# Four row buffers instead of two in a Mamba-and-experts layer kernel, with its side work sorted anew and one more state weighed by GpSimd

## Chip, cores and metric

One Trainium2 chip, all 8 cores in one launch, no exchange between them. The metric is the device time in microseconds of the slowest core. Engines: TensorE (PE, its weight loads PEld), VectorE (DVE), ScalarE (ACT), GpSimd (POOL), and SyncE (SP), which issues transfers.

## What is computed

The input x is 2 sequences of 2048 tokens with 256 channels. A layer norm, a selective state-space block with 16 states per channel, a residual, a second layer norm, a block of 8 experts (2 chosen per token, hidden size 352) with a shared expert, and a second residual:

```python
xc = silu(causal_conv4(layernorm(x)) + conv_b)
delta = softplus(xc @ Wd.T + bd);  Bm = xc @ Wb.T;  Cm = xc @ Wc.T
A = -exp(log_a)
h = exp(A * dt) * h + dt * xt * bt        # for each token, 256 x 16 states
y = sum over states of h * ct
x = x + (y * sigmoid(layernorm(x) @ Wg.T + bg)) @ Wo.T + bo
x = x + routed_experts(layernorm(x)) + shared_expert(layernorm(x))
```

## The kernel before

**Split over cores.** Each core owns 512 tokens of one sequence and gets the up to 1536 tokens before them in reversed order, padded with zeros where there are fewer. So there are four chunks of 512 tokens: chunk 0 is "near", chunks 1 and 2 are "far", chunk 3 is "own". For near and far tokens only the state at the start of the own tokens is wanted. It is a sum over tokens of exp(A x running sum of delta) times input, and needs no scan. For own tokens a real scan is made.

**Units.** The main work is a list of 64 units, `units`: 16 near (state n, both halves of the channels), 32 far (state n, half h), 16 own (state n). Unit q runs through four engines:
- ACT (`decay`, L883 and L887) makes exp(negA x R), R being the running sum of delta.
- The input of the state, u x B row, is made by one of three: by TensorE (`make_input`, L1475) as a product of turned u (`uT`) with a diagonal matrix of B values, into PSUM; by GpSimd (L683, L686) or by DVE (L1136, L1139) as a product with the B row, into SBUF. `PE_INPUT` and `DVE_INPUT` say which states are whose; the rest is GpSimd's.
- DVE (`reduce`, L1147 near, L1150 far) multiplies the two and adds up over the tokens; for own units `scan` (L1165) runs the recurrence.
- For own units the state is then weighed with the C row (`weigh`: GpSimd L694 for the states in `POOL_C`, DVE L1179 for the others) and TensorE adds it up in PSUM (`sum_state`: L1509 turns GpSimd's, L1514 adds DVE's). After GpSimd's last state the sum is copied by ACT (L918), turned back (L1523), and completed by DVE's states; `gate_states` (L1213) then reads it.

**Buffers.** Whichever of decay and input is not made by TensorE or meant for PSUM lies in `ring`, 5 places in SBUF: for unit q one waits until q - 5 is used. The other lies in one of three PSUM slots (`slot_of`). A B row is broadcast from DRAM over the 128 partitions by `load_row` (L585) into one of two buffers `Bb[:, g % ROWS]`; load g waits until all inputs made from load g - 2 exist. Diagonals are made by GpSimd (L645) or ACT (L863, L861), the states in `DIAG_ACT`. For the states in `SCALED` ACT scales uT itself, and TensorE only turns the result (8 products instead of 8 with their weights each, half as long).

**Side work.** What makes chunks ready runs in between: statistics, normalise (`norm`), turn by TensorE (`turn`, copied by ACT L758 or DVE L1043), convolution (DVE L1004 and L1007, or TensorE L1385 for the pairs in `PE_CONV`), silu (ACT L764, L767, another function table: each change costs an ACT_TABLE_LOAD), `z` (TensorE L1394, L1396), softplus (ACT L774, L776), `delta` (DVE L1022), `R` (DVE L1038 or L1035), `u` (GpSimd L659), the B and C rows `br` (TensorE L1406, copied to `bcT` by ACT L784 or DVE L1054, then stored), `bt` (L1336, copied to `BT`), `ut` (L1336, copied to `uT`). z(c, h), br, bt and ut share PSUM banks 0 and 1, and each waits until the one before it in its bank has been read (`place_free`).

**What sets the order.** Each engine works through its own list in program order. `STEPS` says, by engine, ahead of which unit which piece of side work stands: ("soft", 2, 0) in list "act" under 13 is softplus of chunk 2, half 0, ahead of unit 13's decay. Filler products (`fill`, L1529, nothing is read of them) stand where `START_FILL`, `OWN_FILL`, `JOB_FILL` (in `warm`: behind the wait for the bank, ahead of the job's wait for its data) and `INPUT_FILL` put them. `DIAG_AHEAD` and `ACT_AHEAD` say how many units ahead a diagonal is made, `POOL_LAG` how far GpSimd weighs behind the unit count.

Of the kernel before, what the change touches and what calls it, by code (L numbers as in the profile page):

```python
# [54 lines left out]
R_Z = ((0, 0), (0, 1))  # L55
# [17 lines left out]
        18: [("conv", 3, 0)],
        19: [("conv", 3, 1)],
        24: [("gate", 3, 0)],
        26: [("gate", 3, 1), ("z", 3, 0)],
# [4 lines left out]
    "act": {
        0: [("std", 0, 0), ("norm", 0, 0), ("decays", 0, 0), ("std", 1, 0), ("turn", 0, 0), ("std", 2, 0), ("silu", 0, 0),
            ("silu", 0, 1), ("bias", 0, 0), ("turn", 1, 0), ("soft", 0, 0), ("std", 3, 0), ("soft", 0, 1), ("norm", 2, 0),
            ("norm", 2, 1)],
        1: [("turn", 2, 0)],
        2: [("silu", 1, 0), ("silu", 1, 1), ("bt", 0, 0)],
        4: [("soft", 1, 0)],
        5: [("std", 4, 0)],
        6: [("silu", 2, 0), ("silu", 2, 1)],
        7: [("soft", 1, 1)],  # L90
        8: [("norm", 3, 1), ("br", 1, 0)],
        9: [("ut", 1, 0)],
        13: [("soft", 2, 0), ("soft", 2, 1)],
        14: [("br", 2, 0), ("bt", 2, 0)],
        23: [("silu", 3, 0), ("silu", 3, 1)],
        24: [("gate", 3, 0)],
        26: [("gate", 3, 1), ("soft", 3, 0)],
        30: [("soft", 3, 1)],
        34: [("sigm", 3, 0)],
        35: [("br", 3, 0)],  # L100
        44: [("bt", 3, 0)],
        46: [("ut", 3, 0)],
    },
    "dve": {
        0: [("stats", 0, 0), ("shift", 0, 0), ("norm", 0, 1), ("stats", 1, 0), ("bias", 0, 0), ("shift", 1, 0),
            ("norm", 1, 0), ("stats", 2, 0), ("head", 1, 0), ("shift", 2, 0), ("conv", 0, 0), ("norm", 1, 1),
            ("stats", 3, 0), ("delta", 0, 0), ("shift", 3, 0), ("R", 0, 0), ("delta", 0, 1), ("br", 0, 0), ("R", 0, 1),
            ("conv", 1, 0)],
        1: [("ut", 0, 0)],
        2: [("stats", 4, 0), ("conv", 2, 0)],  # L110
        3: [("halo", 3, 0), ("delta", 1, 0)],
        5: [("R", 1, 0), ("const", 0, 0)],
        6: [("shift", 4, 0), ("delta", 1, 1)],
        8: [("R", 1, 1)],
        9: [("bt", 1, 0)],
        11: [("delta", 2, 0)],
        12: [("delta", 2, 1)],
        14: [("R", 2, 0), ("norm", 3, 0), ("R", 2, 1), ("ut", 2, 0)],
        15: [("turn", 3, 0)],
        25: [("delta", 3, 0)],  # L120
        29: [("delta", 3, 1)],
    },
# [1611 lines left out]
```

## Time and profile before

| | |
|---|---|
| Median of 3 runs | 219.49 us (218.61 to 220.84) |
| Profiled execution | 221.37 us, span of the slowest core (1) 219.6 us |
| Spans of the cores | 214.6 to 219.6 us |
| Busy on core 1 | TensorE 191.9 (87%), DVE 177.0 (81%), ACT 165.6 (75%), GpSimd 108.2 (49%) |

In the profile a line of the timeline gives start and length in us, engine, line of the kernel, operation, what is written from what, the count that is merged in the line, and in brackets how long the engine was idle before it and what ended that. A fp32 product of TensorE counts as two records. On core 1 the near units run from about 31 to 77 us, the far ones to 130.4, the own ones to about 172, and the experts to the end.

### The profile page before, as it was taken

The numbers are of one execution on the slowest core, as the hardware profiler recorded it, in microseconds if no ns is written. First come the engines' busy times: TensorE is split into PE (matmuls) and PEld (weight loads), VectorE is DVE, ScalarE is ACT, GpSimd is POOL, SyncE is SP. The second block draws the span as 40 slices with busy tenths as digits, with TensorE's granted clock in tenths as the row PEclk, the third lists the DMA queues.
The fourth block names the chain that finished last, engine by engine and source line by source line (L and its number), as shares of the span: only waits on it lengthen the run. The fifth ranks groups of instructions, "written<-read, shape, count | busy, mean of one in ns | idle before, by whom it ended". The sixth has DMA issues, their size and how long they took to land.

```text
span 219.6 us, 3571 instructions; the slowest of 8 cores (214.6 to 219.6 us)
## 1 busy us (share of the span) xinstructions
PE 191.9 (87%) x1164; PEld 138.7 (63%) x1164; DVE 177.0 (81%) x353; ACT 165.6 (75%) x282; POOL 108.2 (49%) x71
## 2 busy tenths in 40 slices
PE   8989787968997996869989997999968869999993
PEld 2443344525854942366689877999956648866672
DVE  2895588999989985959889789999989655378883
ACT  2568899788976988769998499999994044398860
POOL 1121219275942098099999977999990000000000
PEclk9999999979999999999999999999999999999999
DMA  4928151999697522634333880586200000000003
GB/s 140 270 81 142 31 124 38 127 164 160 93 246 114 157 34 95 128 68 95 97 110 51 118 309 3 104 107 126 54 0 0 0 3 0 0 0 3 1 0 96
DMA packets 9442, 19.17 MB, mean 87 GB/s; under 512 B 1232, under 2 KB 3792, under 8 KB 9424
## 3 DMA queue, kind: packets, MB, share of 16 engines
q1 hardware_dynamic: 7552, 15.25, 31.0%
q0 software_dynamic: 1152, 3.15, 9.2%
q10 hardware_dynamic: 720, 0.55, 0.9%
q8 instruction: 9, 0.15, 0.3%
q14 instruction: 9, 0.07, 0.1%
HBM read 21.31 MB, written 0.79 MB: 101 GB/s over the span
## 4 chain that ended last, share of the span: by engine, by line
PE 53%; DVE 14%; issue 11%; DMA 8%; ACT 6%; POOL 5%; DVEq 0%; ACTq 0%; POOLq 0%; SPq 0%
PE banks L1475 18%; PE banks L1396 5%; PE banks L1618 5%; DMA Bb<-bc_far 4%; PE banks L1631 4%; PE banks L1509 4%; DVE ring L1150 3%; PE banks L1336 3%; PE banks L1608 3%; PE banks L1406 3%; PE banks L1601 2%; PE banks L1514 2%; POOL ring L683 2%; DMA xin<-x 2%; DVE xin L1165 2%
## 5 line engine op out<-in xcount | busy, mean ns | idle before, releaser
L1475 PE MATMUL banks<-diag,uT 128*128 128x128 f32 x512 | 62.0, 278 | 5.1 <-DVE ring L1150 4.4
L1475 PEld LDWEIGHTS banks<-diag,uT 128*128 128x128 f32 x512 | 59.7, 193 | 10.6 <-DVE ring L1150 7.8
L1150 DVE SCALAR_TENSOR_TENSOR ring<-banks,ring 128x1024 f32<-128x1024 f32 x32 | 38.0, 1221 | 9.4 <-POOL ring L683 6.4
L683 POOL TENSOR_TENSOR ring<-u,Bb 128x1024 f32<-128x1024 f32 x14 | 32.9, 2377 | 15.1 <-DMA Bb<-bc_far 9.3
L1165 DVE TENSOR_TENSOR_SCAN xin<-ring,h_first,banks 128x512 f32<-128x512 f32 (+1 forms) x20 | 23.1, 1206 | 0.9 <-ACT ring L887 0.6
L883 ACT ACTIVATE banks<-R,negA 128x1024 f32<-128x1024 f32 x16 | 17.7, 1115 | 5.6 <-DVE ring L1150 4.5
L1147 DVE SCALAR_TENSOR_TENSOR ring<-banks,ring 128x512 f32<-128x512 f32 x32 | 20.5, 682 | 1.0 <-POOL ring L686 0.6
L887 ACT ACTIVATE ring<-delta_own,negA 128x512 f32<-128x512 f32 x28 | 18.4, 708 | 0.0
L883 ACT ACTIVATE ring<-R,negA 128x1024 f32<-128x1024 f32 x16 | 17.3, 1137 | 0.0
L1396 PE MATMUL banks<-xc,wf 128*128 128x512 f32 x32 | 17.1, 661 | 0.0
L659 POOL TENSOR_TENSOR u<-delta,xc 128x512 f32<-128x512 f32 x6 | 7.6, 1269 | 18.3 <-DVE delta L1022 18.3
L645 POOL TENSOR_SCALAR_AFFINE_SELECT diag<-BT 128x1024 f32<-128x1024 f32 (+1 forms) x13 | 12.4, 961 | 7.6 <-ACT BT L793 7.5
L694 POOL TENSOR_TENSOR xn<-xin,xc 128x1024 f32<-128x1024 f32 x6 | 14.2, 2373 | 3.4 <-DVE xin L1165 3.1
L1314 DVE SCALAR_TENSOR_TENSOR u<-banks,share,u 128x256 f32<-128x256 f32 x30 | 13.0, 476 | 3.6 <-PE banks L1631 2.1
L863 ACT ACTIVATE diag<-ident,BT 128x128 f32<-128x128 f32 x48 | 15.1, 387 | 0.0
L940 ACT ACTIVATE xc<-banks 128x1024 bf16<-128x1024 f32 (+1 forms) x16 | 12.1, 807 | 2.1 <-PE banks L1618 2.1
L887 ACT ACTIVATE banks<-R,negA 128x512 f32<-128x512 f32 x18 | 11.6, 678 | 1.9 <-DVE ring L1147 1.2
L1529 PE MATMUL banks<-still 128*128 128x512 bf16 x42 | 12.0, 449 | 1.1 <-DVE still L959 1.1
L1385 PE MATMUL banks<-xpT,gate 128*128 128x512 f32 x24 | 10.9, 598 | 1.7 <-DVE xpT L1047 1.2
L1618 PE MATMUL banks<-xc,wuT 128*128 128x512 bf16 (+1 forms) x54 | 11.8, 355 | 0.0
L1631 PE MATMUL banks<-wdT,uT 128*128 128x256 bf16 x96 | 11.8, 273 | 0.0
L686 POOL TENSOR_TENSOR ring<-u,Bb 128x1024 f32<-128x1024 f32 x5 | 11.8, 2363 | 0.0
(167 smaller groups left out, 364.6 us busy)
## 6 DMA issues: line engine op xcount, KB each, us to landing
Bb<-bc_far SPq DMA_DIRECT2D x8, 512.0 KB, 5.0
xc<-bc_own SPq DMA_DIRECT2D x12, 256.0 KB, 6.6
wuT<-w_up POOLq DMA_DIRECT2D x4, 384.0 KB, 9.4
wdT<-w_down POOLq DMA_DIRECT2D x4, 384.0 KB, 10.9
Bb<-bc_near SPq DMA_DIRECT2D x3, 512.0 KB, 7.8
xin<-x SPq DMA_DIRECT2D x2, 512.0 KB, 9.3
more_c<-bc_own SPq DMA_DIRECT2D x4, 256.0 KB, 6.4
xpT<-w_tail SPq DMA_DIRECT2D x1, 776.0 KB, 7.8
```

What stands on the lines that cost most here:

```text
L683: g.tensor_tensor(sum_in_sbuf(q), u[:, h, a:b], row, ALU.mult).then_inc(input_pool, 1)
L694: g.tensor_tensor(weighed(n), state(n), c_row(n).unsqueeze(1).broadcast_to([P, DH, CH]), ALU.mult).then_inc(weighted_p, 1)
L863: last = s.activation(diag[:, d % DIAGS, k * P:(k + 1) * P], ident[:], ACT.Copy, scale=BT[:, a // P + k, n:n + 1])
L883: last = s.activation(dst, R[:, h, a:b], ACT.Exp, scale=negA[:, h, n:n + 1])
L887: last = s.activation(both(dst)[:, i], src, ACT.Exp, scale=negA[:, i, n:n + 1])
L1147: last = v.scalar_tensor_tensor(out=both(drop)[:, i], in0=both(keep)[:, i], scalar=1.0, in1=both(drop)[:, i], op0=ALU.mult, op1=ALU.mult, ...
L1150: last = v.scalar_tensor_tensor(out=drop, in0=keep, scalar=1.0, in1=drop, op0=ALU.mult, op1=ALU.mult, accum_out=acc[:, 1, h, n:n + 1])
L1165: last = v.tensor_tensor_scan(state(n)[:, h, part], both(dec)[:, h, part], both(inp)[:, h, part], first, ALU.mult, ALU.add)
L1396: last = t.matmul(result("z", c, o), WdT[:, h, o * P:(o + 1) * P], xc[:, c, h], start=False, stop=(h == DH - 1))
L1475: last = t.matmul(sum_in_psum(q)[:, col:col + P], uT[:, a // P + k, i * P:(i + 1) * P], diag[:, d % DIAGS, k * P:(k + 1) * P], start=True, ...
L1618: last = t.matmul(up_bank(j)[:, part], wuT[:, e, h, j * P:(j + 1) * P], xb[:, h, part], start=(h == 0), stop=(h == DH - 1))
L1631: last = t.matmul(down_tile(e, k), hq[:, e % 2, j, k * P:(k + 1) * P], wdT[:, e, j, :], start=(j == 0 and k == told[0]), stop=False, skip_ ...
```

## The change

1. **Four row buffers.** `ROWS` is 4. Near and far rows use four buffers: `Bb[:, 0]`, `Bb[:, 1]`, and the places of chunks 1 and 2 of x in `xin`, which are free when these chunks are normalised (there `load_row` waits for that). Each load takes the buffer that has been used least recently; the own rows take one of the first two.
2. **Who makes what.** Near state 6 goes from TensorE to GpSimd, near 11 and 15 from DVE to GpSimd, near 7 and 8 from GpSimd to DVE. Diagonals: near 3 and 14 by ACT (before 4 and 6 and far 0), own 2 by ACT, own 13 by GpSimd. Only own 14 and 15 are scaled by ACT (before 11 to 15).
3. **GpSimd weighs 14 states** instead of 13. State 13 is now turned and added before the copy and the turning back.
4. **Order.** `STEPS` is sorted anew. Fillers: 10 ahead of turning chunk 2, 13 ahead of turning chunk 3, 5 ahead of z(1,1) and of gate(3,1), 3 ahead of z(3,1), 1 or 2 in some other places, 6 instead of 7 ahead of conv(1,1). `INPUT_FILL` names inputs 6, 48 and 50; only unit 50's is made by TensorE. Of the expert weights (four pairs of experts, up and down) both of pair 2 and of pair 3 are loaded in the far stage.

```diff
-ROWS = 2
+ROWS = 4
-SCALED = {'near': (), 'own': (11, 12, 13, 14, 15)}
+SCALED = {'near': (), 'own': (13, 14, 15)}
-POOL_C = (0, 1, 2, 3, 4, 5, 6, 7, 8, 9, 10, 11, 12)
-DIAG_AHEAD = 2
-SUM_LAG, WEIGH_LAG, POOL_LAG = 3, 1, 1
+POOL_C = (0, 1, 2, 3, 4, 5, 6, 7, 8, 9, 10, 11, 12, 13)
+DIAG_AHEAD = 1
+SUM_LAG, WEIGH_LAG, POOL_LAG = 3, 1, 3
-JOB_FILL = {('conv', 1, 1): 7}
-INPUT_FILL = {}
+JOB_FILL = {('conv', 1, 1): 6, ('turn', 2, 0): 10, ('z', 2, 0): 2, ('br', 3, 0): 1, ('turn', 3, 0): 13, ('conv', 2, 1): 2, ('bt', 0, 0): 1, ('z', 1, 1): 5, ('gate', 3, 1): 5, ('z', 3, 1): 3}
+INPUT_FILL = {6: 2, 48: 13, 50: 2}
...
-        8: [("norm", 3, 1), ("br", 1, 0)],
+        15: [("norm", 3, 0), ("ut", 2, 0)],
+        16: [("norm", 3, 1)],
+        18: [("turn", 3, 0)],
...
-        Bb = sb("Bb", [P, ROWS, UNIT])
+        Bb = sb("Bb", [P, 2, UNIT])
...
+        row_buffer = []
+        for part, n, count in loads:
+            free = range(2 if part == "own" else ROWS)
+            row_buffer.append(min(free, key=lambda i: max([g for g, j in enumerate(row_buffer) if j == i], default=i - ROWS)))
+
+        def rows_in(i):
+
+            return Bb[:, i] if i < 2 else xin[:, i - 1].rearrange("p k d -> p (k d)")
+
+        def loads_before(g):
+            return [i for i in range(g) if row_buffer[i] == row_buffer[g]]
...
-                if g >= ROWS:
-                    before, first, rows_before = loads[g - ROWS]
+                if loads_before(g):
+                    before, first, rows_before = loads[loads_before(g)[-1]]
...
+                if row_buffer[g] >= 2 and not loads_before(g):
+                    for j in range(2):
+                        sp.wait_ge(normed[row_buffer[g] - 1][j], len(tiles_in(row_buffer[g] - 1, j)[0]))
...
+            if not turned_back:
+                for j in range(2):
+                    turn_states(j)
```

ACT, around the two silus of chunk 2 (`xc<-u_own` is half 0, `xc<-banks` half 1; `banks<-R` and `ring<-R` are decays, `spl` softplus of chunk 1, half 0 above and half 1 below). Before:

```order
L863 ACTIVATE diag<-ident,BT 128x128 x4
L887 ACTIVATE banks<-R,negA 128x512 x2
L767 ACT_TABLE_LOAD
L767 ACTIVATE xc<-u_own 128x512
L764 ACTIVATE xc<-banks,small_s 128x512
L731 ACT_TABLE_LOAD
L887 ACTIVATE ring<-R,negA 128x512 x2
L774 ACTIVATE spl<-banks 128x512
```

After:

```order
L763 ACTIVATE rstd<-lnv 128x4
L789 ACT_TABLE_LOAD
L789 ACTIVATE xc<-u_own 128x512
L753 ACT_TABLE_LOAD
L909 ACTIVATE banks<-R,negA 128x512 x2
L786 ACT_TABLE_LOAD
L786 ACTIVATE xc<-banks,small_s 128x512
L753 ACT_TABLE_LOAD
L909 ACTIVATE banks<-R,negA 128x512 x2
L796 ACTIVATE spl<-banks 128x512
```

Unit 5's decay now stands between the two silus, with a table load on either side.

TensorE, from the B rows of chunk 2 (32x512) to the convolution of chunk 3 (`xoT,gate`); `bcT` is BT's turn, `u` uT's, `xn` the turning of chunk 3, `still` fillers, `diag,uT` inputs. Before:

```order
L1406 MATMUL banks<-xc,wf 32x512 x2
L1336 MATMUL banks<-ident,bcT 128x32 x4
L1336 MATMUL banks<-ident,u 128x128 x8
L1475 MATMUL banks<-diag,uT 128x128 x8
L1336 MATMUL banks<-ident,xn 128x128 x8
L1475 MATMUL banks<-diag,uT 128x128 x16
L1385 MATMUL banks<-xoT,gate 128x512 x8
```

After:

```order
L1428 MATMUL banks<-xc,wf 32x512 x2
L1497 MATMUL banks<-diag,uT 128x128 x8
L1358 MATMUL banks<-ident,bcT 128x32 x4
L1358 MATMUL banks<-ident,u 128x128 x8
L1551 MATMUL banks<-still 128x512 x13
L1358 MATMUL banks<-ident,xn 128x128 x8
L1497 MATMUL banks<-diag,uT 128x128 x16
L1407 MATMUL banks<-xoT,gate 128x512 x8
```

The input of state 14 now comes before the two turns, and 13 fillers before chunk 3's turning; the first far inputs (x16) follow that turning as before.

ACT at the same place, from the copy of chunk 2's B rows on (`xn` normalises two tiles of chunk 3, `uT` and `xoT` are copies that were DVE's). After:

```order
L806 ACTIVATE bcT<-banks,small_s 32x512
L909 ACTIVATE ring<-R,negA 128x512 x2
L771 ACTIVATE xn<-xin,shift,rstd 128x256 x2
L819 COPY uT<-banks 128x1024
L909 ACTIVATE banks<-R,negA 128x512 x2
L771 ACTIVATE xn<-xin,shift,rstd 128x256 x2
L905 ACTIVATE ring<-R,negA 128x1024 x2
L780 COPY xoT<-banks 128x2x512
```

Before, ACT had only BT's copy, decays and diagonals there; two of the tiles were normalised by ACT 16 us earlier and two by DVE.

## Rows read from the trace of the kernel before

**Rows 1.** Spans and mean granted TensorE clock, two of the cores.
```profile
core 1: 219.6 us, clock 0.992
...
core 3: 214.6 us, clock 0.992
```

**Rows 2.** Timeline of GpSimd, core 1: start, length in us, instruction, idle before.
```profile
45.95 2.36 POOL L686 TENSOR_TENSOR ring<-u,Bb 128x1024 f32<-128x1024 f32 x1
...
76.79 9.33 POOL L683 TENSOR_TENSOR ring<-u,Bb 128x1024 f32<-128x1024 f32 x4 [9.25 <-DMA Bb<-bc_far]
86.06 1.10 POOL L645 TENSOR_SCALAR_AFFINE_SELECT diag<-BT 128x1024 f32<-128x1024 f32 x1
92.96 4.69 POOL L683 TENSOR_TENSOR ring<-u,Bb 128x1024 f32<-128x1024 f32 x2 [5.80 <-DVE ring L1150]
...
125.60 4.71 POOL L686 TENSOR_TENSOR ring<-u_own,Bb 128x1024 f32<-128x1024 f32 x2
```

**Rows 3.** Timeline of GpSimd, core 3, the same place.
```profile
74.38 9.36 POOL L683 TENSOR_TENSOR ring<-u,Bb 128x1024 f32<-128x1024 f32 x4 [6.96 <-DMA Bb<-bc_far]
...
87.81 2.36 POOL L683 TENSOR_TENSOR ring<-u,Bb 128x1024 f32<-128x1024 f32 x1 [2.04 <-DMA Bb<-bc_far]
```

**Rows 4.** The chain that ended last, core 1: start, us, what.
```profile
71.49 5.08 DMA Bb<-bc_far
```

**Rows 5.** Timeline of TensorE, core 1.
```profile
46.41 3.26 PE L1396 MATMUL banks<-xc,wf 128*128 128x512 f32 x4
...
66.23 1.90 PE L1406 MATMUL banks<-xc,wf 128*32 128x512 f32 x4 [0.29 <-DVE delta L1022]
...
72.86 1.06 PE L1336 MATMUL banks<-ident,xn 128*128 128x128 f32 x8 [0.23 <-DVE uT L1063]
73.76 3.74 PE L1475 MATMUL banks<-diag,uT 128*128 128x128 f32 x32
...
86.09 3.70 PE L1435 MATMUL banks<-xoT,WgT 128*128 128x512 f32 x8 [1.72 <-ACT xc L764]
...
96.72 2.05 PE L1475 MATMUL banks<-diag,uT 128*128 128x128 f32 x16 [1.81 <-DVE ring L1150]
...
115.85 7.41 PE L1475 MATMUL banks<-diag,uT 128*128 128x128 f32 x64 [1.39 <-DVE ring L1150]
...
128.63 1.90 PE L1529 MATMUL banks<-still 128*128 128x512 bf16 x8
```

**Rows 6.** Timeline of ACT, core 1.
```profile
22.37 2.06 ACT L749 ACTIVATE xn<-xin,shift,rstd 128x256 f32<-128x256 f32 x4
...
45.37 0.67 ACT L764 ACTIVATE xc<-banks,small_s 128x512 f32<-128x512 f32 x1
46.05 1.28 ACT L731 ACT_TABLE_LOAD   x1
...
68.18 0.68 ACT L784 ACTIVATE bcT<-banks,small_s 32x512 f32<-32x512 f32 x1 [1.49 <-PE banks L1406]
```

**Rows 7.** Timeline of DVE, core 1.
```profile
23.10 0.73 DVE L1054 TENSOR_SCALAR bcT<-banks,small_s 32x512 f32<-32x512 f32 x1
...
46.50 2.90 DVE L1038 TENSOR_TENSOR_SCAN R<-one,R,delta 128x512 f32<-128x512 f32 x1
...
71.56 1.19 DVE L1063 COPY uT<-banks 128x1024 f32<-128x1024 f32 x1
```

**Rows 8.** TensorE by stretches, cores 1, 6: us, busy, granted clock, DMA share, GB/s.
```profile
46.00:48.00 2.00, 1.91 (x4) 0.74 1.01 163
48.00:50.00 2.00, 2.00 (x5) 0.50 1.08 183
...
36.00:40.00 4.00, 4.00 (x14) 0.68 0.38 70
```

**Rows 9.** The chain that ended last, end of the own states.
```profile
167.47 1.13 DVE xn L1179
...
168.64 3.73 PE banks L1514 x16
```

More of the change, by code:

```diff
@@ L70 @@
         13: [("z", 2, 1)],
-        14: [("br", 2, 0), ("bt", 2, 0), ("ut", 2, 0)],
+        14: [("br", 2, 0)],
+        15: [("bt", 2, 0), ("ut", 2, 0)],
         16: [("turn", 3, 0)],
[L73 to L76, printed above, removed]
+        19: [("conv", 3, 0)],
+        20: [("conv", 3, 1)],
+        22: [("gate", 3, 0)],
+        24: [("gate", 3, 1)],
+        26: [("z", 3, 0)],
         29: [("z", 3, 1)],
-        32: [("br", 3, 0)],
@@ L79 @@
-        44: [("bt", 3, 0), ("ut", 3, 0)],
+        33: [("br", 3, 0)],
+        42: [("bt", 3, 0)],
+        44: [("ut", 3, 0)],
     },
     "act": {
-        0: [("std", 0, 0), ("norm", 0, 0), ("decays", 0, 0), ("std", 1, 0), ("turn", 0, 0), ("std", 2, 0), ("silu", 0, 0),
-            ("silu", 0, 1), ("bias", 0, 0), ("turn", 1, 0), ("soft", 0, 0), ("std", 3, 0), ("soft", 0, 1), ("norm", 2, 0),
-            ("norm", 2, 1)],
+        0: [("std", 0, 0), ("std", 1, 0), ("norm", 0, 0), ("norm", 1, 0), ("turn", 0, 0), ("decays", 0, 0), ("std", 2, 0),
+            ("silu", 0, 0), ("bias", 0, 0), ("silu", 0, 1), ("turn", 1, 0), ("soft", 0, 0), ("soft", 0, 1), ("std", 3, 0),
+            ("br", 0, 0), ("norm", 2, 1), ("norm", 2, 0)],
@@ L85 @@
         1: [("turn", 2, 0)],
[L86 to L89, printed above, removed]
+        2: [("bt", 0, 0), ("silu", 1, 0), ("silu", 1, 1)],
+        5: [("soft", 1, 0), ("std", 4, 0), ("silu", 2, 0)],
+        6: [("silu", 2, 1)],
         7: [("soft", 1, 1)],
-        8: [("norm", 3, 1), ("br", 1, 0)],
+        8: [("br", 1, 0)],
         9: [("ut", 1, 0)],
+        10: [("bt", 1, 0)],
@@ L103 @@
+        31: [("soft", 3, 1)],
+        36: [("sigm", 3, 0)],
+        41: [("br", 3, 0)],
+        43: [("bt", 3, 0)],
+        48: [("ut", 3, 0)],
     },
     "dve": {
[L105 to L108, printed above, removed]
+        0: [("stats", 0, 0), ("stats", 1, 0), ("shift", 0, 0), ("bias", 0, 0), ("norm", 0, 1), ("shift", 1, 0),
+            ("stats", 2, 0), ("head", 1, 0), ("shift", 2, 0), ("conv", 0, 0), ("norm", 1, 1), ("stats", 3, 0),
+            ("delta", 0, 0), ("R", 0, 0), ("shift", 3, 0), ("delta", 0, 1), ("R", 0, 1), ("stats", 4, 0), ("conv", 1, 0)],
@@ L109 @@
         1: [("ut", 0, 0)],
[L110 to L121, printed above, removed]
+        2: [("conv", 2, 0)],
@@ L122 @@
+        4: [("delta", 1, 0)],
+        7: [("delta", 1, 1), ("R", 1, 0)],
+        11: [("halo", 3, 0)],
+        12: [("R", 1, 1), ("delta", 2, 0), ("shift", 4, 0), ("delta", 2, 1)],
+        13: [("u", 2, 1)],
+        14: [("bt", 2, 0), ("R", 2, 0), ("R", 2, 1)],
+        16: [("const", 0, 0)],
+        28: [("delta", 3, 0)],
+        30: [("delta", 3, 1)],
+        35: [("u", 3, 1)],
     },
     "pool": {
-        0: [("up", 0, 0), ("down", 0, 0), ("u", 0, 0)],
-        1: [("u", 0, 1)],
-        3: [("up", 0, 1), ("down", 0, 1), ("u", 1, 0)],
```

59 lines of the change are left out of this document (30 added, 29 removed).

## The prediction

> **What bounds the kernel now.** I read the spans of the cores first: core 1 is the slowest with 219.6 us, core 3 the fastest with 214.6 [rows 1]. The reader should see the same program spread by 5.0 us at the same clock. Then GpSimd's timeline in the far stage, on both. GpSimd waits 9.25 us for its first far row on core 1, makes four inputs (9.33), one diagonal (1.10), and then stands still for 5.80 before the input of state 4 [rows 2]; core 3 stands still for only 2.04 there, and its row says for what: the transfer of the row [rows 3]. The row of state 4 may be asked for only when state 2's is used up, since there are two buffers, and a far row lands 5.08 us after its issue [rows 4]. Core 3's first far input also comes 76.79 - 74.38 = 2.41 earlier. 2.41 + 3.76 = 6.2 us, against a difference of 5.0 in the spans: what the cores differ by is row transfers.
>
> Next TensorE's timeline on core 1, since whatever is faster than the rows ends there [rows 5]. It turns chunk 3 at 72.86, starts the far inputs at 73.76 and goes on to the fillers ahead of the own states at 128.5. In these 54.7 us it has six waits, the first 1.72, the longest 1.81, the last but one 1.39, together 6.45; 48.3 are work. So when the rows cost nothing, the far stage still takes TensorE about 50.
>
> Last, what leads up to 72.86: silu of chunk 2's second half (ACT, 45.37) frees the bank for z(1,1), delta's product for chunk 1, whose long part starts at 46.41; then come softplus, delta, u, and in TensorE's order z(2,0), z(2,1), and after softplus and delta the B rows of chunk 2 at 66.23, their copy by ACT at 68.18, the store, the far rows [rows 5, 6].
>
> **The change, part by part.** All times below are the schedule of core 1 redone with the durations of its rows and the new order.
>
> *Before the near units.* ACT now copies the B rows of chunk 0 (0.68 like the copy of chunk 2's [rows 6]; DVE took 0.73 from 23.10 on [rows 7]) ahead of normalising chunk 2 (22.37, 2.06 long). It can start only when TensorE's product is there, at 23.05 or so, and the normalising ends at 25.8 instead of 24.4. TensorE puts 10 filler products (1.90 / 8 = 0.24 each, from the eight ahead of the own states [rows 5]) ahead of turning that chunk: 24.3 to 26.65, turned at 27.5. ACT's copy ends at 28.55 against 27.3: +1.25. In return DVE's statistics of chunk 4 (1.8) fall into its idle time; nothing waits for them.
>
> *Near units.* DVE gives away the uT copy of chunk 2 (1.19 [rows 7]), an equally large copy of turned chunk 3, and two tiles of chunk 3's normalising (0.7), and takes one u (0.6): about 2.5 less, and 1.8 less for the statistics; it is no longer what is late. ACT takes these three (about 3.0), gives back two near diagonals' worth (2.5), and now separates the two silus of chunk 2 by a decay, which costs two more table loads of 1.28 [rows 6]. From 28.55: decay 1.25, BT 0.25, table and two silus 3.3 (with waits for both convolutions), diagonal 1.2, table 1.3, decays 3.7, softplus 1.2, std 0.5, then table, silu, table, decay, table, silu 6.4. That makes 47.5 where the trace has 46.05: +1.45, with ACT never idle.
>
> z(1,1) gets 5 fillers behind exactly this wait: 1.2. In the trace z(1,1) itself ran long, 3.26 for four records that take 1.98 elsewhere, since TensorE, after 2.2 us of idling, was granted 0.74 of its clock from 46 to 48 and 0.50, the lower of its levels, from 48 to 50 [rows 5, 8]. With full clock the fillers and z take 1.2 + 2.3 = 3.5, as long as now (49.66 before, 51.1 after): the chain stays +1.45. With the half clock on them it is +3.1. I take full clock and keep the other end for the range. The input of state 6 leaves TensorE (-2.4), but behind z(1,1) TensorE waits for delta and u, so this gives nothing.
>
> From there the intervals are those of before: z(2) gets 2 fillers (0.47), so z(2,1) ends at 66.1 (64.1), delta at 68.1, B rows at 68.3 to 70.2, copied at 70.9 (68.88): +2.0.
>
> *Into the far stage.* Now TensorE makes the input of state 14 before the BT turn (72.1), then BT (72.5), ut(2) (73.8, waits for DVE's copy). ACT copies uT to 74.9, then decays of unit 15, then two tiles of chunk 3 until 77.2; both halves of that chunk are now ACT's (1.08 each), after the last near units, where one half was done at 52. TensorE meanwhile makes 13 fillers (3.05) from 74.9 on, so it turns chunk 3 at 78.0, against 72.86: +5.1. Far inputs start at 78.9, against 73.76.
>
> *Far stage.* The four row buffers remove GpSimd's wait (-5.8 on core 1, -2.0 on core 3), DVE's 1.4 for its own row, and, through the slots, TensorE's first four waits (4.7 together). Expert weights at units 24, 31 and 36 cost GpSimd 4 issues of about 0.6. GpSimd's own sum is 14 inputs (32.9), 7 diagonals (7.7), one u (1.3), issues (2.5), two own inputs (4.7): 49 us from 76.6, so 125.6 where the trace has 130.3 [rows 2]. It is no longer late. TensorE is: 78.9 + 48.3 of work + 9 fillers (5, 3 and 1: 2.1) + the 1.4 that input 40 waits for unit 37's slot [rows 5] + 0.45 for the slot of the last pair = 131.2, against 128.5. The last reduction and the first state's carry need 1.5: the own states start at 132.7 where they started at 130.6: **+2.1**. Fillers before a unit that isn't made by TensorE (numbers 6 and 48 of the table) are never issued, and cost nothing.
>
> *Own states.* GpSimd weighs 14 states instead of 13. Now DVE weighs state 13 at 167.47 and TensorE needs 16 records, 3.73, before the gate at 172.47 [rows 9]; that is 41.8 behind 130.64. After: GpSimd starts 2.6 behind the stage's start, 14 x 2.36 + one diagonal 0.65 + 0.4 = 36.7; TensorE turns the state (0.9), ACT copies (1.1, two parts), the copies are turned back (0.5 behind the second), the first halves of 14 and 15 take 1.87: 41.2. **-0.6**. Three states (11, 12, 13), no longer scaled ahead by ACT, cost TensorE 0.9 more each unscaled; by 2.66 a state against DVE's 2.41 it gets level with DVE just at state 12, so up to 0.5 may be lost. Cost from both sides: -1.3 (ACT is 1.3 earlier at the end) to +0.6.
>
> *Sum.* +2.1 - 0.6 = +1.5 on a span of 219.6: 221.1. The profiled execution took 221.37, 1.8 more than its span, and is itself 1.9 above the median of the runs shown, 219.49. On the median: 221.0. The spread of the cores should nearly vanish, for none waits for rows.
>
> At one place a rule of the Trainium skill bears on a step. DVE's running sum at 46.50 took 2.90 where another took 1.27 [rows 7]; GpSimd had begun a product at 45.95, and 48.3 + 1.2 = 49.4 is just where DVE's ends [rows 7, 2]. "SBUF — State Buffer", section "Who interferes with whom", says that a DVE instruction with two SBUF inputs and a GpSimd one that reads SBUF lock each other out; the trace agrees. By that rule the last running sum of chunk 2, now next to the input of state 15, ends 1.3 later; with TensorE late the sum above stays, in the faster rival it takes 1.3 from the gain.
>
> **The rivals.**
> 1. *Far stage not delayed (faster).* If TensorE's extra fillers and ACT's extra work lie in time that is free, far inputs start as now, 73.76 + 48.3 + 2.1 + 1.85 = 126.0, own states at 127.5: -3.1 - 0.6 = 215.8. For it: DVE is relieved by over 4 us, and it had next to no idle time in the near units. Against it: the chain into 66.23 goes by ACT and TensorE [rows 5, 6], and ACT gets longer.
> 2. *Half clock on the 5 fillers (slower).* TensorE idles 1.9 us before them, against 2.2 now. If the clock is at half there, the chain into the far rows and into TensorE is 1.7 later: 222.7. It decides from the point where fillers and z(1,1) together take over 4.5 us. "TensorE: Matmul & The Clock Gate", "What's actually happening", says that activity releases the throttle; by that rule the added fillers could also prevent the half clock, which is what the forecast has. The same view shows the low clock at this place on seven cores, core 6 earlier, between 36 and 40; none was free of it [rows 8].
> 3. *GpSimd is what ends the own states.* Its 14th state comes when DVE has nothing left but waits, and any delay of it delays the gate: with 1.2 more (half a product) the own part is +0.6: 222.2.
>
> **How the numbers follow.** Forecast 0.42 (219.3 to 222.8), rival 1 0.26, rival 2 0.24, rival 3 0.08. A measurement tells about 1% from no change, 2.2 us: under 217.3 is faster, over 221.7 slower. Forecast: 0.28 same, 0.14 slower. Rival 1: 0.24 faster, 0.02 same. Rival 2: 0.06 same, 0.18 slower. Rival 3: half and half. Sum: 0.24 faster, 0.40 same, 0.36 slower. The range goes from just above rival 1's value, 216.0, to a little above rival 2's, 223.5.
>
> **What would show it.** Right: GpSimd without a wait over 1 us between its first far input and its last; silu of chunk 2's second half at about 47; TensorE turns chunk 3 near 78 and then has under 2.5 us of idle time until the own states, which start near 132.7; the cores within 2 us. Wrong: chunk 3 turned before 75, TensorE idle again for over 4 us in the far stage (then GpSimd or DVE is late), or a gate less than 40.5 or more than 42.5 behind the start of the own states.

## The result: 239.5 us, 8.7 per cent slower

The changed kernel takes 239.46 us in the median (238.01 to 242.08, 5 runs) against 219.49; the ratio is 1.087 with a 95% interval of 1.079 to 1.095. The forecast was 221.0, with a range of 216.0 to 223.5. A median is over all runs unless it is said to be of the counted ones, those in which no die was disturbed, which alone go into the ratios and which of the changed kernel are two of five (238.7).

The spans of the cores in the profiled execution, which answer to [rows 1]:

```profile
core 1: 236.2 us, clock 0.957
core 2: 227.8 us, clock 0.985
core 3: 236.0 us, clock 0.949
```

The spread has not vanished, it went from 5.0 to 8.4 us, and it goes with the clock: eight cores run one program, and those that were granted less of TensorE's clock end later. Which core is best changes from run to run: core 2 ends between 227.8 and 240.3. So there are two questions: what all cores lose, core 2 included, and what the others lose on top.

**Core 2, the best.** TensorE's timeline, which answers to [rows 5]:

```profile
48.30 1.26 PE L1551 MATMUL banks<-still 128*128 128x512 bf16 x5 [1.42 <-ACT xc L786]
...
68.74 1.90 PE L1428 MATMUL banks<-xc,wf 128*32 128x512 f32 x4 [0.28 <-DVE delta L1044]
...
75.66 2.99 PE L1551 MATMUL banks<-still 128*128 128x512 bf16 x13 [1.19 <-ACT uT L819]
78.49 1.03 PE L1358 MATMUL banks<-ident,xn 128*128 128x128 f32 x8
79.36 3.74 PE L1497 MATMUL banks<-diag,uT 128*128 128x128 f32 x32
```

B rows at 68.7, chunk 3 turned at 78.5, far inputs at 79.4: the forecast had 68.3, 78.0 and 78.9. Up to here the best core does what the prediction said, 5 us of delay. The other cores turn chunk 3 between 80.4 and 87.0.

**What every core loses in the far stage.** GpSimd's timeline on core 1, with [rows 2] as its counterpart, and VectorE's at the same place (L1049 is u(3,1), own delta times xc; L1172 a reduction):

```profile
121.16 2.38 POOL L705 TENSOR_TENSOR ring<-u,Bb 128x1024 f32<-128x1024 f32 x1
123.48 1.10 POOL L667 TENSOR_SCALAR_AFFINE_SELECT diag<-BT 128x1024 f32<-128x1024 f32 x1
124.53 2.34 POOL L705 TENSOR_TENSOR ring<-u,Bb 128x1024 f32<-128x1024 f32 x1
126.83 1.54 POOL L667 TENSOR_SCALAR_AFFINE_SELECT diag<-BT 128x1024 f32<-128x1024 f32 x1
133.33 2.36 POOL L705 TENSOR_TENSOR ring<-u,Bb 128x1024 f32<-128x1024 f32 x1 [4.95 <-DVE ring L1172]
```
```profile
74.41 0.69 DVE L1049 TENSOR_TENSOR u<-delta,xc 128x512 f32<-128x512 f32 x1
...
121.19 6.24 DVE L1049 TENSOR_TENSOR u_own<-delta_own,xc 128x512 f32<-128x512 f32 x1
```

The same line and shape takes 0.69 us at 74.41, with no GpSimd instruction near, and 6.24 at 121.19. It started 0.03 behind a GpSimd product, and it was held through that product, the diagonal and the next product; it ended in the second diagonal, which was stretched to 1.54. On all eight cores it takes 6.1 to 6.3. The four row buffers are not what holds it: with two in the changed kernel it is held 7.2 to 8.3 us on all cores (experiment 3), and in the kernel before GpSimd had no gap on core 1 either from 92.96 to the end of the last row of [rows 2]. What is new is that VectorE has this product at all. TensorE waits for the reductions queued behind it (timeline, then its stretches: us, busy, granted clock, DMA share, GB/s; core 1):

```profile
130.92 5.89 PE L1497 MATMUL banks<-diag,uT 128*128 128x128 f32 x32 [5.62 <-DVE ring L1172]
```
```profile
122.00:126.00 4.00, 3.30 (x30) 1.00 0.69 133
126.00:130.00 4.00, 0.00 (x0) 0.80 0.00 0
130.00:134.00 4.00, 3.08 (x14) 0.50 0.07 16
```

After 5.6 us without work TensorE gets the lower of its two levels, 1.2 GHz, and 32 records that take 3.84 elsewhere take 5.89. So one product of 0.7 us costs its holding, 5.6, and 2 us of clock. TensorE's wait is 5.5 to 5.7 us on all eight cores.

"SBUF — State Buffer", section "Who interferes with whom", in the Trainium skill says that of a two-input VectorE instruction and a GpSimd one that reads SBUF, the one that issues later blocks until the other is done. The kind of instruction agrees with the trace; the size does not: by the rule u(3,1) would wait for one product of 2.38, and it waited through three instructions.

**What the other cores lose in the front.** VectorE's convolution of chunk 1 on cores 3 and 2, and GpSimd's on core 3:

```profile
29.26 6.84 DVE L1029 SCALAR_TENSOR_TENSOR u_own<-xpT,small_s,u_own 128x512 f32<-128x512 f32 x3
```
```profile
30.14 2.33 DVE L1029 SCALAR_TENSOR_TENSOR u_own<-xpT,small_s,u_own 128x512 f32<-128x512 f32 x3
```
```profile
29.26 2.35 POOL L708 TENSOR_TENSOR ring<-u,Bb 128x1024 f32<-128x1024 f32 x1 [3.93 <-DMA Bb<-bc_near]
...
32.16 2.35 POOL L708 TENSOR_TENSOR ring<-u,Bb 128x1024 f32<-128x1024 f32 x1
```

Before, GpSimd's first near input stood behind a diagonal that waited for BT(0), and began at 32.1 us or later on every core. The change gives that diagonal to ACT; on cores 0, 3 and 5 the row lands early, GpSimd runs beside the convolution and holds it (4.3, 6.8 and 6.4 us). The half clock near 38 us came on seven cores, though. On cores 1 and 6 the convolution was free and VectorE's near input behind it was held (3.4 us each); on cores 4 and 7 nothing was held and that input waited for its row, on core 7 like this:

```profile
34.16 1.22 DVE L1161 TENSOR_TENSOR ring<-u,Bb 128x1024 f32<-128x1024 f32 x1 [1.80 <-DMA Bb<-bc_near]
```

TensorE then, on core 3 and on core 2:

```profile
32.00:36.00 4.00, 0.26 (x1) 1.00 0.77 141
36.00:40.00 4.00, 1.94 (x8) 0.53 0.98 172
40.00:44.00 4.00, 3.30 (x5) 0.50 1.12 184
```
```profile
32.00:36.00 4.00, 2.20 (x11) 1.00 1.09 191
36.00:40.00 4.00, 3.47 (x17) 1.00 0.84 172
```

A core that loses time here works on at half clock, and comes to the next waits at another time: core 3 has a second such stretch from 60 to 66, core 1 at 56 to 60 and again at 80 to 84; cores 4 and 6 have a second between 54 and 60, core 4 a third from 78 to 82. Before, each core had one stretch, near 48 us or (core 6) near 36.

**Own states.** From h_first (the state at the start of the own tokens) to the gate 41.95 us on core 1, 42.05 before.

### The profile page after: what moved, and what is told of

It is laid out like the page before. It is cut to its first block, busy times and chain, and to the rows that moved or that the text cites. A ratio compares the mean times of both kernels' runs of the same rounds, so it can differ in the third digit from the quotient of the medians.

```text
span 236.2 us, 3664 instructions; the slowest of 8 cores (227.8 to 236.2 us)
## 1 busy us (share of the span) xinstructions
PE 207.2 (88%) x1215; PEld 145.6 (62%) x1215; DVE 186.9 (79%) x348; ACT 169.1 (72%) x282; POOL 116.5 (49%) x71
## 4 chain that ended last, share of the span: by engine, by line
PE 67%; DVE 15%; issue 7%; ACT 4%; DMA 2%; POOLq 1%; POOL 1%; DVEq 0%; SPq 0%
PE banks L1497 25%; PE banks L1418 6%; PE banks L1531 5%; PE banks L1643 4%; PE banks L1551 4%; PE banks L1656 4%; PE banks L1428 4%; DVE ring L1158 3%; PE banks L1358 3%; DVE ring L1172 3%; PE banks L1633 2%; DMA xin<-x 2%; PE banks L1626 2%; DVE u_own L1029 2%; PE banks L1585 2%
## 5 line engine op out<-in xcount | busy, mean ns | idle before, releaser
L1497 PE MATMUL banks<-diag,uT 128*128 128x128 f32 x544 | 67.8, 282 | 8.5 <-DVE ring L1172 8.5
L1497 PEld LDWEIGHTS banks<-diag,uT 128*128 128x128 f32 x544 | 65.4, 198 | 13.8 <-DVE ring L1172 10.6
L1172 DVE SCALAR_TENSOR_TENSOR ring<-banks,ring 128x1024 f32<-128x1024 f32 x32 | 37.8, 1220 | 7.8 <-PE banks L1497 7.8
L1551 PE MATMUL banks<-still 128*128 128x512 bf16 x85 | 24.5, 435 | 3.0 <-ACT uT L819 1.2
L705 POOL TENSOR_TENSOR ring<-u,xin 128x1024 f32<-128x1024 f32 x8 | 18.8, 2363 | 7.0 <-DVE ring L1172 5.8
L1551 PEld LDWEIGHTS banks<-still 128*128 128x128 bf16 x85 | 9.0, 110 | 15.8 <-issue 6.5
L716 POOL TENSOR_TENSOR xn<-xin,xc 128x1024 f32<-128x1024 f32 x7 | 16.5, 2369 | 3.8 <-DVE xin L1187 3.5
L708 POOL TENSOR_TENSOR ring<-u,Bb 128x1024 f32<-128x1024 f32 x5 | 14.3, 2858 | 5.9 <-DMA Bb<-bc_near 5.9
L667 POOL TENSOR_SCALAR_AFFINE_SELECT diag<-BT 128x1024 f32<-128x1024 f32 (+1 forms) x13 | 14.1, 1092 | 5.9 <-issue 5.6
L705 POOL TENSOR_TENSOR ring<-u,Bb 128x1024 f32<-128x1024 f32 x6 | 14.1, 2357 | 5.0 <-DVE ring L1172 5.0
L885 ACT ACTIVATE diag<-ident,BT 128x128 f32<-128x128 f32 x52 | 16.5, 390 | 0.0
L909 ACT ACTIVATE banks<-R,negA 128x512 f32<-128x512 f32 x20 | 12.9, 677 | 0.2
```

The source lines that it names most:

```text
L705: g.tensor_tensor(sum_in_sbuf(q), u[:, h, a:b], row, ALU.mult).then_inc(input_pool, 1)
L716: g.tensor_tensor(weighed(n), state(n), c_row(n).unsqueeze(1).broadcast_to([P, DH, CH]), ALU.mult).then_inc(weighted_p, 1)
L885: last = s.activation(diag[:, d % DIAGS, k * P:(k + 1) * P], ident[:], ACT.Copy, scale=BT[:, a // P + k, n:n + 1])
L909: last = s.activation(both(dst)[:, i], src, ACT.Exp, scale=negA[:, i, n:n + 1])
L1172: last = v.scalar_tensor_tensor(out=drop, in0=keep, scalar=1.0, in1=drop, op0=ALU.mult, op1=ALU.mult, accum_out=acc[:, 1, h, n:n + 1])
L1497: last = t.matmul(sum_in_psum(q)[:, col:col + P], uT[:, a // P + k, i * P:(i + 1) * P], diag[:, d % DIAGS, k * P:(k + 1) * P], start=True, ...
```

## The experiments

Each was timed beside the kernel before, in three rounds. "Changed kernel" is the one with the change in full.

**1. u(3,1) back on GpSimd.**
```
 dve: -35: [("u", 3, 1)]
 pool: +45: [("u", 3, 1)]
```


> Changed kernel with one step moved back: u(3,1), own delta times xc, is GpSimd's again (ahead of unit 45), not VectorE's (ahead of unit 35). Theory A (a VectorE instruction with two SBUF inputs is held for as long as GpSimd's instructions follow each other without a gap): the 6.2 us instruction at L1049 and the 5.6 us that TensorE waits behind it vanish, the half-clock stretch behind them as well, GpSimd pays 1.25 of its own: own states start 6 to 8 us earlier, 231 to 234 us against 239.5. Rival B (TensorE and ScalarE are late by their own chains, VectorE's wait only uses up slack): within 2 us of 239.5.


234.3 us (230.8 to 235.8), 5.2 less; by the counted runs, two of each, 231.8 us and 6.9 less. From chunk 3's turning to h_first it takes 53.9 us on six of the cores (59.6 to 62.8 in the changed kernel, 53.1 to 57.6 before): the far stage that the prediction had in mind. Theory A held. The far stage got 3.9 to 8.9 us shorter, 6.8 in the median of the cores. The median of all runs lies 0.3 above the range expected, that of the counted runs in it; in the profiled run the slowest core (5) had the worst front, with chunk 3 turned at 88.2.

**2. One wait, nothing moved.**
```
 def make_input(q):   # GpSimd
+    if q == 38: pool.wait_ge(u_made[OWN], DH)
```


> Changed kernel with one wait added and nothing moved: GpSimd's input of unit 38 (at 121.16 us on core 1) also waits until VectorE has made u(3,1). Theory A (VectorE's instruction is held only because GpSimd's instructions run beside it without a gap): u(3,1) takes 0.7 us instead of 6.2, GpSimd loses 1 to 2 us that its ring of five absorbs, TensorE's 5.6 us wait and the half-clock stretch at 122 to 134 us are gone on all cores; time as with u(3,1) on GpSimd, 232 to 235 us against 239.5. Rival G (the instruction is slow on VectorE for another reason, its operands' place say, or the step is only late in its engine's row): still 6 us and 238 to 241 us.


233.9 us (ratio 1.056, 1.039 to 1.073). GpSimd's and VectorE's rows on core 1, and TensorE's stretch:

```profile
119.14 2.38 POOL L707 TENSOR_TENSOR ring<-u,Bb 128x1024 f32<-128x1024 f32 x1 [0.82 <-DVE u_own L1051]
```
```profile
118.08 0.80 DVE L1051 TENSOR_TENSOR u_own<-delta_own,xc 128x512 f32<-128x512 f32 x1
```
```profile
130.00:134.00 4.00, 3.48 (x31) 1.00 0.93 174
```

This is the experiment that decides: the product stays on VectorE, with its operands and its place in the row, GpSimd only stands still for 0.82 us, and 6.24 becomes 0.80 (0.69 on six cores, 1.33 on core 5). The far stage is 53.9 to 55.7 us long again. A wait *added* makes the kernel 5.5 us faster. Rival G is out.

**3. Two row buffers in the changed kernel; four in the kernel before.**
```
-ROWS = 4
+ROWS = 2
```


> Changed kernel with two row buffers in place of four (ROWS = 2), all else as changed. Theory A: GpSimd stands still again while its far rows land, VectorE's far n = 3 inputs go through in 1.2 to 2 us instead of 7, the first near row lands at 30 to 31 us instead of 32 to 36 on every core, so the first TensorE stretch at half clock is gone: 3 to 6 us off, 233 to 236 us. u(3,1) still costs some 5 us. Rival C (buffers are worth the 2 to 6 us that GpSimd waited before, the loss is elsewhere): GpSimd waits 2 to 6 us for rows, and the time goes up to 241 to 245 us.


242.4 us (1.103, 1.095 to 1.111): 2.9 slower, not faster. The time is rival C's, and GpSimd waits for a far row again (5.7 us on core 1). Theory A was right of the inputs of far state 3: both take 1.2 us on all cores, where with four buffers they take 1.2 to 7.0. It was wrong of the whole, and of u(3,1), which is held longer with two buffers than with four. Here core 1:

```profile
124.52 7.22 DVE L1049 TENSOR_TENSOR u_own<-delta_own,xc 128x512 f32<-128x512 f32 x1
```

TensorE waits 7.7 to 8.9 us behind it, against 5.5 to 5.7. So part of the 2.9 is u(3,1), and what the buffers are worth without it this run does not show. In the front VectorE's first near input starts at 31.3 to 36.5 us with two buffers too, on four cores behind a held convolution (6.4 to 6.7 us). But with two buffers it waits for its row on no core, with four on three (0.2 to 1.8 us). So my belief that four near rows asked for together land late stands for some cores; the held convolution is the larger delay.

The reverse, the tables of before with ROWS = 4:


> Kernel before with its own tables, and only the four row buffers of the change (ROWS = 4). Theory A: GpSimd's row waits go, but VectorE's near and far inputs are held behind it (the 1.2 to 2 us far inputs grow to 4 to 7), and near rows requested together land later: 221 to 226 us. Rival C (buffers alone are good): the row waits of 2 to 6 us go and nothing replaces them: 214 to 218 us.


222.2 us (1.011, 1.005 to 1.017). As Theory A had it, and with the holding it named: the second of VectorE's inputs of far state 3 takes 3.3 us on all cores, 1.2 before. Then four buffers for the far rows alone:
```
-free = range(2 if part == "own" else ROWS)
+free = range(ROWS if part == "far" else 2)
```


> Kernel before, with four buffers for the far rows alone and two for the near rows. Four for both gave 1.011 of the time before. Theory: the far part of that loss comes from VectorE's n = 3 inputs being held by GpSimd once GpSimd no longer stands still for rows (stretches at half clock at 86 to 98 us on cores 0, 2, 4), the near part from near rows that land late; with two near buffers the first input is at 30 to 31 us again, and the time is 218 to 221 us. Rival C (four buffers are good where rows are waited for): 214 to 217 us.


222.3 us (1.011, 1.001 to 1.022), more than expected; the near rows' buffers cost nothing in this kernel. And with waits on GpSimd against the holding:
```
+if q in (24, 25): pool.wait_ge(*input_of(q - 2))   # GpSimd
```


> Kernel before with four buffers for the far rows and the same two waits on GpSimd, nothing else. Four far buffers alone gave 1.011. Theory A: the loss was VectorE's n = 3 inputs; with the waits 216.5 to 219 us. Rival: the loss of the four buffers has another cause (GpSimd running ahead of the transfers of chunk 3), 221 to 223 us.


220.2 us (1.003, 0.999 to 1.007). The input of unit 23, without the waits and with them, on core 7:

```profile
86.21 3.30 DVE L1151 TENSOR_TENSOR ring<-u,Bb 128x1024 f32<-128x1024 f32 x1
```
```profile
87.76 1.22 DVE L1153 TENSOR_TENSOR ring<-u,Bb 128x1024 f32<-128x1024 f32 x1
```

The second input's 1.2 is as expected; the first, unit 22's, stays at 2.1. The time fell by 0.8 per cent (the intervals overlap), to that of before and not under the 219 hoped for: the row waits that four buffers remove were mostly free. The cores still spread, from 214.5 to 218.4, and GpSimd still waits 7.2 to 10.1 us for its first far row.

**4. The own stage alone** (in the kernel before: 14 states, SCALED and DIAG_ACT of the change, POOL_LAG 3).


> Kernel before with the own-stage part alone: GpSimd weighs 14 states (with lag 3), scaled states 13 to 15, ScalarE's own diagonals as changed. Theory: own stage shorter by 0.6, as predicted (range -1.3 to +0.6): 217.5 to 220 us. Rival D (the 14th state makes GpSimd the end of the own stage): 220.5 to 223 us.


222.1 us (1.011, 1.008 to 1.015), and 43.7 us from h_first to the gate on five cores, 45.3 on three. GpSimd's timeline (core 1 here, 2.6 on all) names the reason, one that I had not thought of:

```profile
152.39 0.64 POOL L660 TENSOR_SCALAR_AFFINE_SELECT diag<-BT 128x512 f32<-128x512 f32 x1 [2.60 <-PE banks L1490]
```

I had left DIAG_AHEAD at 2, and GpSimd waits 2.6 for a free slot of the diagonals. With one unit ahead among the own units, as the change has it:


> Kernel before with the own-stage part alone as in the run before (14 states on GpSimd with lag 3, scaled states 13 to 15, ScalarE's own diagonals), and the own diagonals of GpSimd built one unit ahead instead of two, as the change has them. Theory: the 2.6 us that GpSimd waited ahead of the diagonal of state 13 is gone, the own stage takes 41.9 to 42.0 us from h_first to the gate in place of 43.7: 218.5 to 220 us. Rival D (GpSimd's 14th state ends the stage late by itself): 43 us or more, 220.5 to 223 us.


219.2 us (0.998, 0.995 to 1.000), 41.97 us to the gate. The part is worth 0.1.

**5. The diagonal ahead of GpSimd's first near input.**
```
-first_unit(...) <= q + DIAG_AHEAD
+first_unit(...) <= q + (3 if q == 1 else DIAG_AHEAD)
```


> Changed kernel with one GpSimd row put back in its place: the diagonals of near unit 4 stand ahead of GpSimd's first near input, as a diagonal did before, so that this input waits for BT(0) (31 us) and does not run beside VectorE's convolution of chunk 1. Theory A (GpSimd's inputs from 29.3 to 30.2 us on cores 0, 3 and 5 hold the convolution, 6.8 us for three instructions that take 2.3 elsewhere, and what follows is at half clock): the convolution takes 2.3 us on every core, VectorE's first near input starts by 33 us everywhere, chunk 3 is turned at 78 to 83 us on every core instead of 78.5 to 87, and the slowest core ends at 231 to 236 us in place of 239.5 (core 1's stretches at half clock stay). Rival E (the spread of the cores comes from the DMA, whose near rows land late for everyone): first input still 34 to 36 us on three cores, 239 to 240 us.


238.8 us (236.7 to 239.9). The convolution is free on every core, as expected; here core 3:

```profile
29.01 2.58 DVE L1029 SCALAR_TENSOR_TENSOR u_own<-xpT,small_s,u_own 128x512 f32<-128x512 f32 x3
31.51 3.38 DVE L1161 TENSOR_TENSOR ring<-u,Bb 128x1024 f32<-128x1024 f32 x1
```

But now VectorE's near input is held on some cores (3.38, 1.22 alone), the slowest core ended at 236, and the time hardly moved. Chunk 3 is turned at 82.7 in the median of the cores, 82.5 in the changed kernel. It was one of several holdings in the front, and taking it away moved the holding to the next instruction on three cores. Together with experiment 1:


> Both edits together: u(3,1) back on GpSimd, and the diagonals of near unit 4 ahead of GpSimd's first near input. Theory A: the two holds are in different stages and add up: 234.3 less 2 to 5 us, 229 to 232 us, what is left being the fillers and the later chain of ScalarE that the prediction summed to 5 us, and stretches at half clock. Rival E: as with u(3,1) alone, 234 us.


231.4 us (1.054, 1.049 to 1.058), 2.9 below experiment 1 by the medians of all runs, but 0.4 by the counted runs, and its runs (230.6 to 232.2) overlap with those of experiment 1 (230.8 to 235.8). That the diagonal is worth anything is not shown.

**6. No added fillers.**
```
-JOB_FILL = {('conv', 1, 1): 6, ('turn', 2, 0): 10, ...
-INPUT_FILL = {6: 2, 48: 13, 50: 2}
+JOB_FILL = {('conv', 1, 1): 7}
+INPUT_FILL = {}
```


> Changed kernel with the old fillers only (7 ahead of conv(1,1)) in place of the change's list; the work of the kernel is the same, fewer matmuls into banks that are overwritten. By the sum of the prediction 5 fillers ahead of z(1,1) and 13 ahead of turning chunk 3 cost 1.3 to 3.0 us each on the path, so far inputs start some 4 us earlier: 234 to 237 us. Rival F (the fillers hold the clock up, and without them more of the z matmuls run at half clock): one or two more stretches at 0.5 granted clock in the front, 239 to 243 us.


233.3 us (1.061, 1.057 to 1.065), 6.2 less, a little more than expected. Chunk 3 is turned at 77.4 in the median of the cores against 82.5. Rival F had a true part: on core 1 TensorE now gets half clock at a place where, with the ten fillers ahead of turning chunk 2, it was granted 1.00 (stretches of 2 us):

```profile
26.00:28.00 2.00, 2.00 (x8) 0.50 0.67 174
28.00:30.00 2.00, 2.00 (x7) 0.68 1.04 253
```

The clock given up without them costs less than they do. All three edits together:


> Three edits together: u(3,1) back on GpSimd, the diagonals of near unit 4 ahead of GpSimd's first near input, no added fillers. If the parts add up (5.2 by u(3,1), 6.2 by the fillers, some 2 by the diagonals once u is back): 224 to 227 us. If the fillers were only covered by the other two (or their place is taken by half clock): 229 to 231 us. What is left above 219.5 is then ScalarE's and VectorE's re-sorted front.


225.6 us (1.023, 1.015 to 1.032). The parts add up: by the counted runs 6.9, 0.4 and 5.4 make 12.7, and 13.6 is measured.

**7. The rest of the front.** The order of before up to unit 16, then the change's far and own stage, u(3,1) on GpSimd:


> Kernel before up to unit 16 (its tables, its two near row buffers, its fillers), then the change's far stage (four buffers for the far rows, its far steps and diagonals one unit ahead) with u(3,1) on GpSimd, and the change's own stage. Theory: chunk 3 turned at 73.4 us as before, far stage 53.9 us from there on every core (57.6 on core 1 before, 53.9 with u(3,1) back on GpSimd in the changed kernel), own stage 0.1 shorter: slowest core 3 us earlier, 215.5 to 217.5 us. Rival H (the far stage ran at 53.9 only because chunk 3's inputs started late): 218.5 to 222 us.


223.9 us (1.020, 1.009 to 1.031): my table had far 0's diagonal ahead of u(2,1) on GpSimd, and TensorE waited 3.1 us for that u. With that diagonal on ACT, as before:


> As the run with the old front and the new far stage, but far 0's diagonals stay with ScalarE, so that GpSimd's u(2,1) no longer stands behind a diagonal that waits for BT(2) (3.1 us of TensorE's wait at 72.7 us there). Theory: chunk 3 turned at 73.4 instead of 77 us, far stage 54 to 57 us (VectorE's n = 3 inputs still beside GpSimd, 2.5 to 3.3 us each): 218 to 220.5 us. Rival H (the far part is no faster in any case once VectorE's inputs are held): 221 us or more.


220.5 us (1.011, 1.006 to 1.015). Chunk 3 is turned at 72.5 to 74.4; what experiment 6 left in the front, 5.1 us (4.6 by the counted runs), is gone with the old front. With the two waits of experiment 3:


> The same kernel with two waits added on GpSimd: it starts its rows of unit 24 and 25 only when VectorE has made its inputs of unit 22 and 23 (far n = 3). Theory A: both inputs take 1.2 us instead of 2.5 to 3.3 (one of 7 possible), no half-clock stretch at 86 to 100 us, TensorE-bound far stage of 53.9 us on all cores: slowest core 1 to 3 us below the run without the waits, 215.5 to 218 us, faster than the kernel before. Rival I (GpSimd has no slack there, its 49 us of rows end later by the waits): not faster than the run without them, GpSimd's row ends 2 us later and TensorE waits for its inputs.


220.3 us (1.007, 1.004 to 1.009): not faster than the kernel before. The expectation that both inputs take 1.2 fell. GpSimd, let go by the first input, starts at 87.94 on core 7 and so holds the second, which VectorE starts at 88.92 (2.13 and 2.46 us for the two):

```profile
87.94 2.36 POOL L700 TENSOR_TENSOR ring<-u,Bb 128x1024 f32<-128x1024 f32 x1 [1.16 <-DVE ring L1155]
```
```profile
85.73 2.13 DVE L1155 TENSOR_TENSOR ring<-u,Bb 128x1024 f32<-128x1024 f32 x1
...
88.92 2.46 DVE L1155 TENSOR_TENSOR ring<-u,Bb 128x1024 f32<-128x1024 f32 x1
```

The two silus of chunk 2 side by side again, in the kernel with three edits undone:


> The kernel with three edits undone (225.6 us), and the two silu steps of chunk 2 back together on ScalarE, so that its exponentials and two table loads of 1.28 us no longer stand between them. By the prediction's term (ScalarE 1.45 later) and the 49.8 us at which silu(2,1) ran on core 6, z(1,1) comes 1 to 3 us earlier: 223 to 225 us. Rival J (z(1,1) is bound by conv(2,1) on TensorE and VectorE's sums, silu has slack): within 0.7 of 225.6.


227.5 us (223.4 to 231.3): the runs scatter too much to say anything of 1 us. In its profile chunk 3 is turned at 76.6 in the median, 77.7 without the edit. Open.

The change's order of the front on ACT and VectorE alone, then on TensorE alone, both on the kernel of 220.5:


> The kernel with the old front and the new far stage (220.5 us), given the change's order of the front (units 0 to 15) on ScalarE and VectorE alone, with u(2,1) on VectorE; TensorE, GpSimd, SyncE and the fillers stay old. Theory: the 4.6 us by which chunk 3 is still turned later in the kernel with three edits undone (77.7 us in the median of the cores, 73.1 here) lie in this order: two more table loads of 1.28 us and the exponentials between the silu steps, statistics ahead of the convolution, the late copy of B: 223 to 226 us, chunk 3 turned at 76 to 78 us. Rival K (TensorE's own order makes the delay): 220 to 222 us.


231.3 us, more than expected: 10.8 more than its base. VectorE's first near input is held on all eight cores (3.37 or 3.38), z(1,1) starts at 51.3 on core 1, and around 40 us TensorE is at or near half clock on every core. Part of it may be that TensorE's old order doesn't suit the other engines' new one.


> The same base, given the change's order of the front on TensorE alone. Theory: its rows wait for ScalarE's and VectorE's results anyway, within 1 us of 220.5. Rival K: z(0,1) and turning chunk 1 ahead of the B rows delay GpSimd's first inputs, 223 to 226 us.


219.5 us (1.002, 0.999 to 1.004). TensorE's order is free. ACT's and VectorE's order alone costs more than the 5 us that are left to explain, so the rest of the loss most likely lies there; which of its steps carries it is open. Who makes what among the near units, GpSimd's and SyncE's order and the near rows' buffers were not tried alone.

**The account**, by the counted runs. From 238.7: u(3,1) -6.9, the diagonal -0.4 (not shown to be other than nothing), fillers -6.3, the rest of the front -4.6. That makes 220.5, some 1 us above the kernel before. The far stage's held inputs may be this 1 us, but the last run, with the same inputs held (1.6 to 3.3 us), took 219.5, so it is not shown. No version beat the kernel before beyond what can be measured. The expert pairs' move to the far stage was not tried alone: experiments 1 to 6 on the changed kernel have it, those from 220.5 us on don't, and its share is inside the rest of the front.

## Why the prediction was wrong

*Front, +5.1 until chunk 3's turning.* On core 2 right to 0.5 us, fillers included. Wrong for seven of eight cores. The step that failed is that every wait keeps its length, "from there the intervals are those of before". The half clock was weighed at one place only, z(1,1); it came between 36 and 47 on seven cores, between 54 and 66 on four and between 78 and 84 on two. In the median the cores turned chunk 3 at 82.5, and of the 4.5 us beyond the forecast the cause is shown only in kind (held VectorE instructions, late rows, half clock), not step by step. The added fillers are 5.1 of the 9.1 us by which the median core turns it later than before: without them it is turned at 77.4 (experiment 6). Even rival 2 (222.7) had one stretch, priced at 1.7. And the time of a kernel is its slowest core's: a sum for one core at full clock is that of the luckiest of eight.

*ACT, silu of chunk 2 at 47.5.* 47.56 on core 2; the two table loads stand around it:

```profile
46.27 1.28 ACT L786 ACT_TABLE_LOAD   x1
47.56 0.69 ACT L786 ACTIVATE xc<-banks,small_s 128x512 f32<-128x512 f32 x1
48.27 1.28 ACT L753 ACT_TABLE_LOAD   x1
```

*Far stage, TensorE-bound, own states at 132.7.* This is the step with the largest error. I listed what VectorE gives away and takes, "takes one u (0.6)", and left out that a second u, u(3,1), goes to VectorE in the far stage, in the middle of GpSimd's densest work: price 0.7 by its row, 6.8 of the far stage by what followed, and 6.9 of the time by the counted runs (5.2 by the medians of all). I had the rule on locking, and used it for a running sum in the near units, 1.3 us. I did not ask of each instruction on VectorE what GpSimd does at that moment in the changed kernel. There it runs without a gap, and on core 1 it did so before the change too. The mechanism without u(3,1) was right: experiment 1 gives 53.9 from turning to h_first, the forecast 54.5 (132.7 less the carry's 0.2 and less 78.0).

*Buffers, -5.8 on core 1, -2.0 on core 3.* The waits for rows went, but on core 1 GpSimd stands still for 5.83 us at 105.73 all the same, now for VectorE, whose input of far state 3 had been held for 6.96. And the gain did not come: experiment 3 shows +2.9 for taking the buffers out of the changed kernel and +1.1% for putting them in alone. At far state 3 what I called GpSimd's wait was also VectorE's turn. That the cores differ by row transfers, and so would end together, was wrong as well: they spread by 3.9 us in experiment 3's last run too.

*Own states, -0.6.* -0.1. Start to gate is 41.7 (189.50 - 147.78) where I had 41.2; within the range given. GpSimd's last state ends 36.9 behind the start, 36.7 was forecast; the half microsecond lies in turning and copying behind it.

```profile
147.78 2.46 DVE L1187 TENSOR_TENSOR_SCAN xin<-banks,h_first,ring 128x512 f32<-128x512 f32 x2
```
```profile
189.50 0.69 DVE L1235 TENSOR_TENSOR u<-banks,gate 128x512 f32<-128x512 f32 x1 [2.23 <-PE banks L1536]
```

*Rivals.* Rival 1 was excluded by the front. Rival 2 had the right kind of mechanism, at one place instead of up to four on a core. Rival 3 did not happen. The one that happened, a product given to VectorE and held behind GpSimd's unbroken row, was not among them, and so the range ended at 223.5.

## What to carry to other kernels

Where a change gives VectorE an instruction with two SBUF inputs, or lets GpSimd run without gaps, list every such instruction that falls beside GpSimd's work, and price it at GpSimd's unbroken run, not at its own length; give it to another engine, or let GpSimd wait for it on a semaphore, which can cost less than a microsecond. A stall of an engine that feeds TensorE is to be priced with the half clock behind it, and for the slowest core, not for a typical one. Buffers that remove a wait are worth what waits on the critical path, and that wait may be what let another engine work.

## What had not been expected of the hardware

- A VectorE product of 0.69 us took 6.24 behind GpSimd products of 2.38 and 2.34 with a diagonal of 1.10 between them, on all cores; with GpSimd still for 0.82 us it took 0.80. With two row buffers it took 7.2 to 8.3. At the boundaries between GpSimd's instructions it was not let in. Other holdings were of one instruction's length or of several: 2.13, 2.46, 3.30, 3.38 for an input of 1.22, and 6.96 on core 1 in the changed kernel. What decides between them is not settled.
- It is not only the plain product: a convolution step (scalar_tensor_tensor with two SBUF inputs) was held as well, 6.84 for three that take 2.33. Reductions with one operand in PSUM kept their 1.22 beside the same GpSimd work.
- Cores that run one program ended 8.4 us apart. Chunk 3 was turned at 78.5 on core 2 with no stretch at half clock before it, and at 87.0 on core 3 with two. The difference is longer waits and half clock together; how it divides was not measured. Nor is the wait alone what brings the half clock: core 1 got it at 56.8 behind a wait of 2.07 and at 80.2 behind one of 1.19, and core 2 waited 2.07 and 1.19 at the same two places and kept full clock.
